# Order of work in the filling slots of a fused sequence block: an earlier mixer norm, earlier tables, a moved weight transpose and eight unread matmuls

## The diff under test

In slots 1 to 9 ScalarE now applies the mixer's norm (`normalise(0, ...)`) straight behind the MLP's norm, ahead of `yn_hi`, and drains the input projection behind `y`. TensorE transposes the mixer's features before the first MLP products. The GpSimd tables of levels 6 to 8 are made up to one slot earlier. The transposes of weight tiles 1 to 7 stand behind the last W2 matmul and before the tokens of the next MLP, where they stood behind the tokens of the next mixer. In slots 1 to 8, eight f32r matmuls of 128 x 512 follow there; they write a bank whose content nobody reads.

```diff
+            TABLES = {1: [(1, 6), (1, 7), (1, 8)], 2: [(2, 6), (2, 7)], 3: [(2, 8)], 4: [(3, 6), (3, 7)], 5: [(3, 8)]}
...
-                if 0 < n <= 2 * (LAYERS - 1):
-
-                    l = (n + 1) // 2
-                    if n == 1:
-                        pool.wait_ge(tables_shared, 1)
-                    for lev in range(SHARED_LEVELS, LEVELS - 1) if n % 2 else range(LEVELS - 1, LEVELS):
-                        double_table(lev, l)
+                if n == 1:
+                    pool.wait_ge(tables_shared, 1)
+                for l, lev in TABLES.get(n, []):
+                    double_table(lev, l)
...
                 if c is not None:
                     normalise(1, c, n)
+                    if filling(n) and m is not None:
+                        normalise(0, m, n)
...
+                if m is not None:
+                    if not filling(n):
+                        normalise(0, m, n)
+                    mixer_input(m)
                 if filling(n) and win_of(n) is not None:
                     win_out(win_of(n))
-                if m is not None:
-                    normalise(0, m, n)
-                    mixer_input(m)
...
+            def weight_transpose(w):
+                pe.wait_ge(w_ready, w + 1)
+                for u in range(2):
+                    width_transpose(("weight", w, u), w_nat[w % 2], u)
...
                 if filling(n) and win_of(n) is not None:
                     win(win_of(n), KH, K)
+                if m is not None and filling(n):
+                    to_features(("mixer features", m), 0, ("mixer tokens", m))
...
                         if 0 in pieces:
-                            if m is not None and filling(n):
-                                to_features(("mixer features", m), 0, ("mixer tokens", m))
                             pe.wait_ge(yn_lo_ready, c + 1)
...
+                        if j == FT - 1 and w is not None and w > 0:
+                            weight_transpose(w)
+                        if j == FT - 1 and n < MID:
+                            for i in range(8):
+                                mm(bank[FF0][:, :], W1_hi[:, layer(c), 0:P], yn_hi[:, :], start=True, stop=True)
                         if j == (FT - 1 if filling(n) else 1):
                             if mlp_of(n + 1) is not None:
                                 mlp_tokens(mlp_of(n + 1))
...
-                if w is not None:
-                    pe.wait_ge(w_ready, w + 1)
-                    for u in range(2):
-                        width_transpose(("weight", w, u), w_nat[w % 2], u)
+                if w == 0:
+                    weight_transpose(w)
```

More of the change, by code:

```diff
@@ L519, in double_table @@
                 pool.wait_ge(table_step, table_steps[0])
+            TABLES = {1: [(1, 6), (1, 7), (1, 8)], 2: [(2, 6), (2, 7)], 3: [(2, 8)], 4: [(3, 6), (3, 7)], 5: [(3, 8)]}
+            assert SHARED_LEVELS == 6 and LEVELS == 9 and LAYERS == 4
             for n in SLOTS:
```

## The computation

```python
# x is (2, 2048, 1024); D = 128, FF = 512, 4 layers
h = layernorm(x) @ Win.T + bin
for l in range(4):
    y = silu(layernorm(h) * ln1_w + ln1_b)
    y = sconv(y)                 # complex decaying recurrence along the sequence, real part: "the mixing"
    h = h + y * scl
    y = layernorm(h) * ln2_w + ln2_b
    h = h + silu(y @ W1.T + b1) @ W2.T + b2
x = x + layernorm(h) @ Wout.T + bout
w = (unpack_4_bit(packed) - 8.0) * scales + w_ortho      # 1024 x 1024
out = x + layernorm(x) @ w.T
```

## Where the time went without the edit

| what | value |
|---|---|
| time, median of 3 runs | 911.04 us (910.74 to 912.3) |
| the profiled execution: its own time, its span | 911.04 us, 909.2 us |
| TensorE busy over the span | 832.1 us, 92% |
| VectorE, ScalarE, GpSimd busy | 66%, 47%, 39% |
| starts of the transposes of the MLP's tokens (line 1087) that follow slots 1 to 9 | 78.34, 99.75, 117.48, 136.88, 155.60, 175.01, 192.96, 211.05, 229.80 us |
| granted TensorE clock, windows that follow the slots 2 to 9 (83 to 99.75, then from one of these starts to about the next) | 1.00, 0.90, 1.00, 0.75, 1.00, 0.84, 1.00, 0.91 |
| slot 3, from 99.75 us: first norm on ScalarE starts, first `yn_hi` starts, `yn` starts, `y` starts, first MLP product with `yn_lo` starts | 103.17, 105.49, 106.17, 109.60, 109.21 us |
| slot 3, VectorE: turning starts, `h` is finished | 110.41, 117.43 us |

### Its profile

The page is one execution under the profiler, slowest core; times in us unless marked ns, Lnnn a source line. Parts: engine busy times, 40 slices in busy tenths (PEclk is TensorE's granted clock), DMA queues, the critical chain, the costliest instruction groups (busy, mean ns, idle before and its releaser), DMA issues.

```text
span 909.2 us, 11601 instructions
## 1 busy us (share of the span) xinstructions
PE 832.1 (92%) x3826; PEld 628.3 (69%) x3826; DVE 597.7 (66%) x1265; ACT 430.9 (47%) x769; POOL 358.0 (39%) x534
## 2 busy tenths in 40 slices
PE   4677777688899999999999999999999999999998
PEld 3555445455677777777778777777777777788886
DVE  6758778779857676767676776756666666344442
ACT  4655655567555555556454545554444444322111
POOL 4646776755534344444243443332222223212210
PEclk8788997999999999999999999999999999999999
DMA  8222211222022212202122211111111111121211
GB/s 279 92 71 82 75 64 63 87 71 91 4 71 70 70 70 69 71 25 70 70 72 69 70 47 47 47 47 47 46 47 47 47 47 47 47 93 47 93 70 46
DMA packets 18705, 61.07 MB, mean 67 GB/s; under 512 B 1939, under 2 KB 3030, under 8 KB 18646
## 3 DMA queue, kind: packets, MB, share of 16 engines
q1 hardware_dynamic: 18596, 60.32, 19.0%
q10 hardware_dynamic: 50, 0.01, 0.0%
HBM read 43.55 MB, written 16.78 MB: 66 GB/s over the span
## 4 chain that ended last, share of the span: by engine, by line
PE 76%; DVE 8%; ACT 7%; POOL 5%; issue 4%; DMA 0%; ACTq 0%; POOLq 0%; DVEq 0%
PE bank L1107 14%; PE bank L1109 14%; PE bank L1108 14%; PE bank L1245 9%; PE bank L1101 5%; PE bank L1154 4%; PE bank L1087 4%; PE bank L1094 4%; PE bank L1227 3%; ACT normed L583 3%; PE bank L1228 3%; PE bank L1235 2%; DVE z L1028 1%; DVE z L1021 1%; POOL bout_rows L510 1%
## 5 line engine op out<-in xcount | busy, mean ns | idle before, releaser
L1107 PE MATMUL bank<-w_hi,x_hi 128*128 128x512 f32 x512 | 210.5, 411 | 1.0 <-DVE x_lo L939 1.0
L1108 PE MATMUL bank<-w_lo,x_hi 128*128 128x512 f32 x512 | 202.2, 395 | 0.0
L1109 PE MATMUL bank<-w_hi,x_lo 128*128 128x512 f32 x512 | 202.2, 395 | 0.0
L701 ACT ACTIVATE ff<-bank,par 128x512 f32<-128x512 f32 x128 | 84.4, 685 | 165.6 <-PE bank L1235 165.6
L443 POOL TENSOR_TENSOR rstd<-var,minus_half 128x4 f32<-128x4 f32 x72 | 78.3, 1088 | 200.8 <-DVE var L867 200.6
L874 DVE TENSOR_TENSOR xr<-bank,xr 128x512 f32<-128x512 f32 x128 | 86.3, 690 | 92.1 <-PE bank L1109 92.1
L426 POOL TENSOR_TENSOR rstd_w<-var_w,minus_half 128x1 f32<-128x1 f32 x64 | 47.8, 747 | 239.0 <-DVE var_w L854 237.9
L1245 PE MATMUL bank<-ff,W2T 128*128 128x512 f32 x256 | 128.7, 601 | 5.9 <-ACT ff L701 5.8
L583 ACT ACTIVATE normed<-bank,shift,rstd 128x128 f32<-128x128 f32 x288 | 108.3, 466 | 9.8 <-POOL shift L445 9.8
L862 DVE BATCH_NORM_STATS2 bn<-bank 128x6 f32<-128x256 f32 x144 | 54.6, 421 | 88.4 <-PE bank L1087 87.7
L1109 PEld LDWEIGHTS bank<-w_hi,x_lo 128*128 128x128 f32 x512 | 96.1, 188 | 23.7
(11 more groups left out here) (134 smaller groups left out, 1331.5 us busy)
## 6 DMA issues: line engine op xcount, KB each, us to landing
xr<-in_L_attn_x_dram SPq DMA_DIRECT2D x36, 512.0 KB, 4.1
out_dram<-xr SPq DMA_DIRECT2D x32, 512.0 KB, 2.9
xin<-in_L_attn_x_dram SPq DMA_DIRECT2D x26, 512.0 KB, 3.3
xr<-in_L_ffn_w_ortho_dram SPq DMA_DIRECT2D x8, 512.0 KB, 3.4
xr<-n_L_ffn_base_packed_dram SPq DMA_DIRECT2D x8, 256.0 KB, 3.7
xr<-in_L_attn_W_dram SPq DMA_DIRECT2D x1, 1024.0 KB, 5.2
z<-in_L_attn_Win_dram SPq DMA_DIRECT2D x1, 512.0 KB, 7.7
normed<-in_L_attn_Wout_dram SPq DMA_DIRECT2D x1, 512.0 KB, 6.2
```

The lines of the kernel that those rows point to most:

```text
L701: nc.scalar.activation(ff[:, j % 2, :], bank[b][:, :], ACT.Silu, bias=col("b1", layer(c) * FT + j)).then_inc(drained[b], 1)
L1107: mm(ps, hi, w_h, start=first, stop=False)
L1108: mm(ps, hi, w_l, start=False, stop=False)
L1109: return mm(ps, lo, w_h, start=False, stop=last)
```

## Measured

The edit cost 0.88% of the run time.

The changed kernel takes 919.02 us (median of 4 runs, 916.17 to 921.0) against 911.06 us before; the ratio is 1.0088, 95% interval 1.0067 to 1.0108. It is slower, outside the stated range. What follows places those 5.1 us; the slower executions have no profile.

What follows compares the result with a forecast made beforehand. TensorE's waits for `h`, 14.4 us in slots 1 to 9, were taken to share in setting the pace. Slot terms +0.7, -1.5 and +0.6 summed to about -0.2 us, plus possible clock dips: 911.2 us expected, from 907.5 to 914.5.

Steps and rivals of the forecast that it cites:

- The mixer's norm starts earlier, and `h` comes 1.9 us sooner in slot 3 and about 3.5 in slot 4.: Mixer's norm no longer waits for `yn_hi` and `yn`; `h` 1.9 us sooner in slot 3, about 3.5 in slot 4.
- The MLP gains less, 0.7 us in slot 3 and 1.2 in slot 4.: `yn_hi` follows a second norm; W2 matmuls still end about 0.7 us sooner in slot 3, 1.2 in slot 4.
- Eight matmuls of 1.9 us and transposes of 0.9 us behind W2 now count in full.: W2 ends after `h`, so work behind it counts: eight f32r matmuls 1.9 us, eight weight transposes about 0.9 us.
- The term of the transposes: Eight weight transposes behind W2 add about 0.9 us on the path; before, they stood where TensorE waited anyway.
- dips of the clock only in every second slot: A remaining clock dip, 0.75 to 0.91 in every second slot, may cost 0.5 us each.
- Slots 3 to 8 grow by 0.7 us in sum.: Slots of about 18.5 us, or 18.8 with an input projection, sum to +0.7 us against slots 3 to 8 before.
- Slot 9, with neither addition, gives back 1.5 us.: Slot 9, without added matmuls or weight transposes, becomes 1.5 us shorter.
- Slot 1 may lose 0.6 us.: Slot 1, bound by VectorE, may become 0.6 us longer.
- The other side, where the matmuls keep the clock full and the MLP gains 0.7 us a slot more, for 906 us.: Rival: full clock in slots 3, 5, 7, 9 and more MLP gain give 906 us; faster by over 0.2% had 0.33.

## Review

### Why the prediction was wrong

The main cause of the measured 8 us: the change makes the mixing early, which by itself is worth 15.7 us, and then puts work on TensorE's way to the next slot, which costs more than that. With the early norm in slots 1 to 8 and the early tables alone the kernel took 896.1 us. With the weight transposes moved as well it took 899.5 us (+3.4), with slot 9 in the new order as well 904.1 us (+4.6), and with the eight unread matmuls as well, which is the changed kernel, 919.0 us (+14.9). The 899.5 us were measured on another chip, beside 910.8 us for the kernel before instead of 911.8; with each kernel taken from its own kernel before, the three steps are +4.4, +3.6 and +15.6 us. They don't simply add: with the matmuls in and only the transposes at the old place the kernel took 908.7 us.

*The mixer's norm starts earlier, and `h` comes 1.9 us sooner in slot 3 and about 3.5 in slot 4.* Right for the start of the mixing, half right for its end. In slot 3 `y` started 7.55 us into the slot instead of 9.85 and the turning 8.36 instead of 10.66, but `h` was finished 16.69 us into it instead of 17.67, only 1.0 us sooner: the scan and the product behind it took longer, beside table work of GpSimd. In slot 4 `h` came 3.3 us sooner (16.0 us into it instead of 19.3), and the wait for the table is gone.

*The MLP gains less, 0.7 us in slot 3 and 1.2 in slot 4.* Too little there, too much later. W2 ended 15.26 us into slot 3 (at 115.83) where it had ended 16.61 us into it, and 15.08 us into slot 4 where it was 16.88: 1.35 and 1.8 us sooner. In slots 5 and 7 it was 1.3 and 1.2 us, but in slots 6 and 8 only 0.1 us, at the lower clock. The gain of the MLP is a part of why norm and tables alone gave 15.7 us.

*Eight matmuls of 1.9 us and transposes of 0.9 us behind W2 now count in full.* Right in kind and in size on the path: they took 1.93 and 0.79 us, and the wait for `h` went from 14.4 to 5.1 us. Taking the eight matmuls out made the kernel 14.9 us faster, and adding them to the kernel before made it 3.9 us slower, near the 4.3 us by which they overshoot its waits. The term of the transposes is a step that failed: seven times 0.9 us were counted, and putting them back alone gave 10.4 us. At the old place they stood in the wait for the next norm. Moved, they leave TensorE idle for 2.25 us in slots 4, 6 and 8 where it was 1.1 to 1.4, and up to 4.0 us in the odd slots where it was at most 3.1. The granted clock then was 0.91 in slots 6 and 8, where it was 1.00 before and 1.00 again with the transposes back. The forecast had dips of the clock only in every second slot, at 0.5 us each; slots 6 and 8 were 2.5 us longer than with the transposes back, 0.8 us of it the transposes themselves. Slot 4 kept 1.00 after the same 2.25 us of idle time, so the length of that idle time alone doesn't say when the clock falls. The Trainium skill, in "TensorE: Matmul & The Clock Gate", Part 1, says that the throttled clock is the default and activity releases it; the traces agree in that the low clock (1.2 of 2.4 GHz) is seen behind idle stretches, such as 2.26 us before the part of the projection of slot 6 that took 3.48 instead of 1.89 us, and slot 4 is the exception.

*Slots 3 to 8 grow by 0.7 us in sum.* They grew by 0.55 us in the profiled execution, and that agreement is luck. The MLP gained more than was counted and the transposes and the clock cost more, and the single slots lie between 17.65 and 19.76 us, where 18.5 and 18.8 were forecast. The prediction's own terms also give 18.7 us for slot 3 and 18.5 for slot 4, and 111.6 us for the six slots against 111.3 before, +0.3 and not +0.7.

*Slot 9, with neither addition, gives back 1.5 us.* This step failed too, and it is the one that the sum of the profiled execution misses. Slot 9 was 2.8 us longer, an error of 4.3 us, and the spans differ by 5.1 us. The forecast looked at TensorE and ScalarE of slot 3 and carried its order over; but in slot 9 GpSimd adds `bout` for 2.35 us before it makes the mixer's power, so the norm that was moved to the front wasn't ready, and `yn_hi` behind it started 1.84 us later in the slot. With slot 9 alone put back the kernel took 916.0 us, 3.0 us less. That is still 4.2 us above the kernel before and above the stated range, while putting the transposes back alone brought it to 908.7 us, into the range: the slot's order explains a part of the loss, and the transposes with the clock more of it.

*Slot 1 may lose 0.6 us.* It ended 1.04 us later. The same point lies anywhere from 77.2 to 80.4 us in the other kernels with the early norm, so this difference can't be put down to the change.

*The other side, where the matmuls keep the clock full and the MLP gains 0.7 us a slot more, for 906 us.* The gain of the MLP came in part (0.65 and 0.6 us more than counted in slots 3 and 4), the clock didn't. Beside the old order the matmuls did raise the clock of slots 5 and 7 to 0.91, lowered that of slot 3 to 0.82, and the kernel was 3.9 us slower. In the changed kernel the mean clock was 0.966 with them and 0.970 without: by taking them out nothing was lost over the whole.

What stays open: the median is 8 us above the kernel before, the profiled run 5.1 us. The other runs go up to 921.0 us and have no trace. Their mean granted clock, 0.966 and 0.967, is no lower than the 0.966 of the profiled one, so a further fall of the clock isn't what the record points to. Slot 9 with its norm at the old place, within the changed kernel, also kept a low clock and 20.20 us instead of 18.75. With the unread matmuls out as well it was 19.47 us at clock 0.82, and with the transposes back too 18.73 us at 0.91, so by these profiles a part goes with the moved transposes; no run tests it alone. The early norm and the early tables weren't run apart either: their 15.7 us are of both together.

### What to carry to other kernels

Once a dependent chain has been shortened to where it ends together with the engine that waited for it, there is no wait left to fill: take filler out, and look again at which of the two ends last. Measure the parts of a bundle singly; here one part (the early norm with the early tables) was worth 15.7 us and the others hid it. Before an operation is moved ahead in an engine's fixed order, read for each kind of slot when its own input is ready, not for the typical slot alone.

### What the runs showed of the hardware

Eight weight transposes (0.79 us), moved out of a wait, cost 10.4 us together in seven slots of one kernel and 3.4 us of another. Seven times their own length is 5.5 us; what goes beyond that in the first kernel stands beside a granted clock of 0.91 against 1.00 in slots 6 and 8 and of 0.82 against 0.90 in slots 5 and 7. Unread f32r matmuls placed just before the tokens didn't prevent this: with them slots 6 and 8 have 0.91, and without them, the transposes still moved, 0.90.

VectorE's scan and second product took longer in the slots where GpSimd doubles the large table at the same time. In slots 3 and 5 of the changed kernel the two scans took 3.20 us where they take 2.45 in slots 6 and 7, without table work, and from the turning to the end of `h` slot 3 needed 8.3 us (108.93 to 117.26) where it needed 7.0 before. Timeline of slot 5 after:

```profile
144.38 1.29 DVE L1023 TENSOR_TENSOR z<-y,turn 128x512 f32<-128x512 f32 x2
144.45 4.15 POOL L510 TENSOR_SCALAR bout_rows<-turn,power 128x512 f32<-128x512 f32 x2
...
145.59 3.20 DVE L1030 TENSOR_TENSOR_SCAN z<-decay,state,z 128x512 f32<-128x512 f32 x2
...
149.37 0.74 POOL L516 TENSOR_TENSOR turn<-bout_rows 128x256 f32<-128x256 f32 x1
...
149.47 1.79 DVE L1041 TENSOR_TENSOR z<-z,turn 128x512 f32<-128x512 f32 x2
```

The last row takes 1.29 us in slots without table work:

```profile
166.36 2.45 DVE L1030 TENSOR_TENSOR_SCAN z<-decay,state,z 128x512 f32<-128x512 f32 x2
...
169.05 1.29 DVE L1041 TENSOR_TENSOR z<-z,turn 128x512 f32<-128x512 f32 x2
```

The Trainium skill, in "GPSIMD Engine Reference", section 1 (Specifications), says that GpSimd shares its SBUF interfaces with VectorE, with contention for VectorE instructions that have two SBUF inputs. The product of the last row of slot 5 has two, and the traces agree there, with 1.79 us beside 1.29. They don't for the first row: that product has two as well, GpSimd works beside it, and it takes its usual 1.29 us. No run here moved the tables alone, so that this overlap is the reason is read from the traces only.
